# Self-attention scores of two key blocks folded into 128 places, and both triangles of the transposed probabilities taken out of the bank by VectorE

### Which function is being tuned?

```python
q = h @ wq_comp @ wq_up                      # 16 heads of 128
q = _rmsnorm(_apply_partial_rope(q, cos, sin), q_norm_w)
k = _rmsnorm(_apply_partial_rope(h @ wk, cos, sin), k_norm_w)
v = h @ wv
mask = (diff >= 0) & (diff < WIN)            # diff = i - j, WIN = 128
scores = jnp.einsum('bhtd,bsd->bhts', q, k) * scale
scores = jnp.where(mask[None, None], scores, -1e+30)
probs = jax.nn.softmax(jnp.concatenate([scores, sink], axis=-1), axis=-1)
attn = jnp.einsum('bhts,bsd->bhtd', probs[..., :t], v)
```

### What was edited?

In steps with two key blocks the scores are made without the mask. VectorE then copies, where the key's index is at most the query's, the own block's score over the neighbour's (`copy_predicated`, inside the PSUM bank), and the maximum, the exponentials, the scaling by GpSimd and the transposes work on 128 places a head. VectorE takes the transposed probabilities out of the bank twice, times a 0/1 triangle each: the own block's part and the neighbour's. These and the values stay fp32, one product a block in place of three. The transposed queries get a bank of their own, `ps_qT`.

```diff
-        window_r = sb("window_r", [P, 2 * P], F32R)
+        window_r = sb("window_r", [P, P], F32R)
...
+        own_place = window[:, 0:P].bitcast(U32).unsqueeze(1).to_broadcast([P, G1, P])
+        own_part = window[:, 2 * P:3 * P].unsqueeze(1).to_broadcast([P, G1, P])
+        prev_part = window[:, 3 * P:4 * P].unsqueeze(1).to_broadcast([P, G1, P])
...
-        v_hi = sb("v_hi", [P, TPB, P], F32R)
-        v_lo = sb("v_lo", [P, TPB, P], F32R)
+        v = sb("v", [P, TPB, P])
...
-        pT_hi = sb("pT_hi", [P, 2, G1 * P], F32R)
-        pT_lo = sb("pT_lo", [P, 2, G1 * P], F32R)
+        pT_own = sb("pT_own", [P, G1 * P])
+        pT_prev = sb("pT_prev", [P, G1 * P])
...
-        ps_pT = ps("ps_pT", (P, 2, 512))
+        ps_pT = ps("ps_pT")
+        ps_qT = ps("ps_qT")
...
 # ScalarE
-                        act.activation(p[:, c % 2, j, 0:w], ps_s[:, j, 0:w], ACT.Exp, scale=q_r[:, c % 4, j:j + 1],
+                        act.activation(p[:, c % 2, j, :], ps_s[:, j, 0:P], ACT.Exp, scale=q_r[:, c % 4, j:j + 1],
...
-                    act.activation(pT_hi[:, 0:n, :], ps_pT[:, 0:n, :], ACT.Copy).then_inc(pT_hi_ready, 1)
...
 # VectorE
-                    dve.tensor_reduce(out=s_max[:, c % 2, :], in_=ps_s[:, :, 0:w], axis=AXX, op=ALU.max).then_inc(s_max_ready, 1)
+                    if len(blocks(c // 4)) == 2:
+                        dve.copy_predicated(ps_s[:, :, 0:P], own_place, ps_s[:, :, P:2 * P]).then_inc(placed, 1)
+                        dve.wait_ge(placed, two_blocks(c + 1))
+                    dve.tensor_reduce(out=s_max[:, c % 2, :], in_=ps_s[:, :, 0:P], axis=AXX, op=ALU.max).then_inc(s_max_ready, 1)
...
+                if 0 <= c - 1 < STEPS:
+                    k = c - 1
+                    dve.wait_ge(pT_made, k + 1)
+                    if k:
+                        dve.wait_ge(a_made, k)
+                    dve.tensor_tensor(out=pT_own[:, :].rearrange("p (a b) -> p a b", a=G1), in0=ps_pT[:, :].rearrange("p (a b) -> p a b", a=G1),
+                                      in1=own_part, op=ALU.mult).then_inc(pT_own_ready, 1)
+                    if len(blocks(k // 4)) == 2:
+                        dve.tensor_tensor(out=pT_prev[:, :].rearrange("p (a b) -> p a b", a=G1), in0=ps_pT[:, :].rearrange("p (a b) -> p a b", a=G1),
+                                          in1=prev_part, op=ALU.mult).then_inc(pT_prev_ready, 1)
                 if 0 <= c + 2 < STEPS:
...
-                    dve.tensor_tensor(out=pT_lo[:, 0:n, :], in0=ps_pT[:, 0:n, :], in1=pT_hi[:, 0:n, :].bitcast(F32), op=ALU.subtract)\
-                        .then_inc(pT_lo_ready, 1)
...
 # GpSimd
-                    pool.tensor_tensor(out=p[:, c % 2, :, 0:w], in0=p[:, c % 2, :, 0:w],
-                                       in1=inv_den[:, c % 2, :].unsqueeze(2).to_broadcast([P, G1, w]), op=ALU.mult).then_inc(p_ready, 1)
+                    pool.tensor_tensor(out=p[:, c % 2, :, :], in0=p[:, c % 2, :, :],
+                                       in1=inv_den[:, c % 2, :].unsqueeze(2).to_broadcast([P, G1, P]), op=ALU.mult).then_inc(p_ready, 1)
...
 # TensorE
-                    for j in range(0, G1, 2):
-                        pe.matmul(ps_s[:, j:j + 2, 0:w], ident_r[:, :], window_r[:, 2 * P - w:].unsqueeze(1).to_broadcast([P, 2, w]),
-                                  start=True, stop=False)
+                    if len(blk) == 1:
+                        for j in range(0, G1, 2):
+                            pe.matmul(ps_s[:, j:j + 2, 0:w], ident_r[:, :], window_r[:, :].unsqueeze(1).to_broadcast([P, 2, w]),
+                                      start=True, stop=False)
...
-                    for kb, slot in enumerate(blk):
-                        last = three(ps_a[:, :], v_hi[:, slot, :], v_lo[:, slot, :], pT_hi[:, kb, :], pT_lo[:, kb, :],
-                                     kb == 0, kb == len(blk) - 1)
+                    last = pe.matmul(ps_a[:, :], v[:, blk[-1], :], pT_own[:, :], start=True, stop=len(blk) == 1)
+                    if len(blk) == 2:
+                        pe.wait_ge(pT_prev_ready, two_blocks(k + 1))
+                        last = pe.matmul(ps_a[:, :], v[:, blk[0], :], pT_prev[:, :], start=False, stop=True)
...
-                        last = pe.transpose(ps_front[:, j * P:(j + 1) * P], q[:, k % 2, j, :], ident[:, :])
+                        last = pe.transpose(ps_qT[:, j * P:(j + 1) * P], q[:, k % 2, j, :], ident[:, :])
...
-                        for kb in range(len(blocks(k // 4))):
-                            last = pe.transpose(ps_pT[:, kb, j * P:(j + 1) * P], p[:, k % 2, j, kb * P:(kb + 1) * P], ident[:, :])
+                        last = pe.transpose(ps_pT[:, j * P:(j + 1) * P], p[:, k % 2, j, :], ident[:, :])
...
-                    queries_read(c)
```

More of the change, by code:

```diff
@@ L15 @@
 U8 = mybir.dt.uint8
+U32 = mybir.dt.uint32
 ALU = mybir.AluOpType
@@ L138, in phase_self_attention @@
         rope = sb("rope", [P, TPB, 4, 32])
-        window = sb("window", [P, 2 * P])
-        window_r = sb("window_r", [P, 2 * P], F32R)
+        window = sb("window", [P, 4 * P])
+        window_r = sb("window_r", [P, P], F32R)
         sinks = sb("sinks", [P, H1])
@@ L163, in phase_self_attention @@
         work = sb("work", [P, 5 * 512])
-        p = work[:, 0:2048].rearrange("p (s j n) -> p s j n", s=2, j=G1)
+        p = work[:, 0:1024].rearrange("p (s j n) -> p s j n", s=2, j=G1)
+        own_place = window[:, 0:P].bitcast(U32).unsqueeze(1).to_broadcast([P, G1, P])
+        own_part = window[:, 2 * P:3 * P].unsqueeze(1).to_broadcast([P, G1, P])
+        prev_part = window[:, 3 * P:4 * P].unsqueeze(1).to_broadcast([P, G1, P])
         x1 = rows[:, 0:2, :]
@@ L222, in phase_self_attention @@
         hT_made, hT_hi_ready, hT_lo_ready = sem("hT_made"), sem("hT_hi_ready"), sem("hT_lo_ready")
-        proj_made, v_hi_ready, v_lo_ready, qck_ready = (
-            sem(n) for n in ("proj_made", "v_hi_ready", "v_lo_ready", "qck_ready"))
+        proj_made, v_ready, qck_ready = (
+            sem(n) for n in ("proj_made", "v_ready", "qck_ready"))
         k_ss_ready, k_eps_ready, k_r_ready, k_mul_ready, k_rope_ready, k_w_ready, k_hat_ready = (
@@ L235, in phase_self_attention @@
             sem(n) for n in ("sink_arg_ready", "sink_exp_ready", "exp_ready", "den_ready", "inv_ready", "p_ready"))
-        pT_made, pT_hi_ready, pT_lo_ready = sem("pT_made"), sem("pT_hi_ready"), sem("pT_lo_ready")
+        placed, pT_made, pT_own_ready, pT_prev_ready = (sem(n) for n in ("placed", "pT_made", "pT_own_ready", "pT_prev_ready"))
         a_made, aT_hi_ready, aT_lo_ready = sem("a_made"), sem("aT_hi_ready"), sem("aT_lo_ready")
@@ L252, in blocks, with two_blocks @@
             return [n4 - 1, n4] if n4 else [n4]
+        def two_blocks(k):
+            return SPB // 4 * 3 * (k // SPB) + max(0, k % SPB - GROUPS)
         def tile_of(c, ahead):
@@ L262, in merge_bank @@
         def merge_bank(m):
-            return (ps_s[:, 0:2, :], ps_s[:, 2:4, :], ps_pT[:, 0:1, :], ps_pT[:, 1:2, :])[m % 4].rearrange("p a n -> p (a n)")
+            return (ps_s[:, 0:2, :].rearrange("p a n -> p (a n)"), ps_s[:, 2:4, :].rearrange("p a n -> p (a n)"), ps_pT[:, :], ps_qT[:, :])[m % 4]
         parts = [(w.rearrange("(c p) n -> p c n", p=P), w_hi[:, :, j * P:j * P + P], w_lo[:, :, j * P:j * P + P])
@@ L379, in _ @@
             act.activation(ident_bf[:, :], ident[:, :], ACT.Copy).then_inc(round_ready, 1)
-            act.activation(window_r[:, :], window[:, :], ACT.Copy, scale=-1.0).then_inc(round_ready, 1)
+            act.activation(window_r[:, :], window[:, P:2 * P], ACT.Copy, scale=-1.0).then_inc(round_ready, 1)
             def split_part(m):
@@ L401, in _ @@
                         act.wait_ge(a_made, 4 * (t - 2))
-                    act.activation(v_hi[:, t % TPB, :], ps_front[:, 2 * P:3 * P], ACT.Copy).then_inc(v_hi_ready, 1)
+                    act.activation(v[:, t % TPB, :], ps_front[:, 2 * P:3 * P], ACT.Copy).then_inc(v_ready, 1)
                     act.wait_ge(qck_ready, t + 1)
@@ L432, in _ @@
                     act.wait_ge(qT_made, k + 1)
-                    act.activation(qT_hi[:, k % 2], ps_front[:, :].rearrange("p (a b) -> p a b", a=G1), ACT.Copy).then_inc(qT_hi_ready, 1)
+                    act.activation(qT_hi[:, k % 2], ps_qT[:, :].rearrange("p (a b) -> p a b", a=G1), ACT.Copy).then_inc(qT_hi_ready, 1)
                 if 0 <= c < STEPS:
-                    w = P * len(blocks(c // 4))
                     act.wait_ge(neg_max_ready, 4 * c + 4)
@@ L512, in _ @@
                 if t is not None:
-                    dve.wait_ge(v_hi_ready, t + 1)
-                    dve.tensor_tensor(out=v_lo[:, t % TPB, :], in0=ps_front[:, 2 * P:3 * P],
-                                      in1=v_hi[:, t % TPB, :].bitcast(F32), op=ALU.subtract).then_inc(v_lo_ready, 1)
                     dve.wait_ge(k_ss_ready, t + 1)
@@ L536, in _ @@
                 if 0 <= c < STEPS:
-                    w, g = P * len(blocks(c // 4)), c % 4
+                    g = c % 4
```

(48 more changed lines are left out.)

### Where does the old version spend its time?

One profiled execution on the slowest core, in us unless ns is written; L12 is line 12 of the kernel. 1 busy time (PEld: TensorE's weight loads), 2 busy tenths in 40 slices (PEclk: granted clock), 3 DMA queues, 4 the chain that ended last, 5 costly groups with the idle time before them and its releaser, 6 DMA issues. The chain is left out here.

```text
span 1711.0 us, 24872 instructions
## 1 busy us (share of the span) xinstructions
PE 1595.3 (93%) x7920; PEld 1134.1 (66%) x7920; DVE 1207.4 (71%) x2297; ACT 1285.2 (75%) x2084; POOL 1311.1 (77%) x1135
## 2 busy tenths in 40 slices
PE   8899999999999997998999999999999878999996
PEld 4578877888887884665666665666556435666664
DVE  2478788776776665777787778777777636776765
ACT  2356578887655553799999999999999946787875
POOL 0477777787777762689998999899899947888880
PEclk9999999999999999999999999999999989999999
DMA  7213234333300101511141114011200320010000
GB/s 253 93 64 78 96 108 123 107 106 111 105 13 7 38 7 39 154 31 35 31 129 39 34 35 126 20 34 35 66 19 25 142 111 1 26 36 28 25 20 25
DMA packets 57170, 110.14 MB, mean 64 GB/s; under 512 B 9229, under 2 KB 13709, under 8 KB 56657
## 3 DMA queue, kind: packets, MB, share of 16 engines
q1 hardware_dynamic: 55488, 107.64, 20.5%
q10 hardware_dynamic: 1552, 0.91, 0.2%
HBM read 71.10 MB, written 18.88 MB: 53 GB/s over the span
## 5 line engine op out<-in xcount | busy, mean ns | idle before, releaser
L1367 POOL TENSOR_TENSOR x_p_lo<-x_p,x_p_hi 128x1024 fp32r<-128x1024 f32 x256 | 606.0, 2392 | 80.4 <-ACT x_p_hi L1159 58.5
L1298 DVE TENSOR_REDUCE x_maxes<-x_ps_a 128x1 f32<-128x1024 f32 x252 | 307.6, 1221 | 143.6 <-PE x_ps_a L1452 140.8
L1130 ACT ACTIVATE x_p<-x_ps_b,x_any_valid 128x1024 f32<-128x1024 f32 x256 | 284.5, 1111 | 45.9 <-PE x_ps_b L1432 38.8
L1159 ACT ACTIVATE x_p_hi<-x_p 128x1024 fp32r<-128x1024 f32 x256 | 271.1, 1059 | 6.0
L1432 PE MATMUL x_ps_b<-x_Q,x_K 100*128 100x512 f32 x512 | 216.6, 504 | 25.9 <-ACT x_p L1130 23.3
L1485 PE MATMUL x_ps_o<-x_p_hi,x_V 128*96 128x512 f32 x512 | 208.7, 408 | 3.0 <-POOL x_p_lo L1367 3.0
L1486 PE MATMUL x_ps_o<-x_p_lo,x_V 128*96 128x512 f32 x512 | 202.3, 395 | 0.0
L1452 PE MATMUL x_ps_a<-x_K,x_Q 99*128 99x512 f32 x504 | 165.4, 409 | 7.4 <-DVE x_maxes L1298 4.7
L429 ACT ACTIVATE a_aT_hi<-a_ps_a 128x512 fp32r<-128x512 f32 x64 | 38.2, 597 | 176.8 <-PE a_ps_a L648 176.8
L1432 PEld LDWEIGHTS x_ps_b<-x_Q,x_K 100*128 100x128 f32 x512 | 86.7, 192 | 124.3 <-ACT x_p L1130 70.4
L441 ACT ACTIVATE a_work<-a_ps_s,a_neg_max,a_q_r 128x256 f32<-128x256 f32 (+1 forms) x256 | 134.6, 548 | 2.6 <-DVE a_neg_max L543 2.5
(11 more groups left out here) (258 smaller groups left out, 4224.6 us busy)
## 6 DMA issues: line engine op xcount, KB each, us to landing
shared<-in_L_ffn_w_gate SPq DMA_DIRECT2D x16, 512.0 KB, 4.4
shared<-in_L_ffn_w_up SPq DMA_DIRECT2D x16, 512.0 KB, 4.2
shared<-in_L_ffn_w_down SPq DMA_DIRECT2D x16, 512.0 KB, 4.1
shared<-in_ctx SPq DMA_DIRECT2D x8, 1024.0 KB, 7.6
x_scratch<-rows SPq DMA_DIRECT2D x31, 256.0 KB, 2.0
x_Q<-x_q_hi SPq DMA_DIRECT2D x112, 64.0 KB, 2.0
shared<-in_L_attn_out_w SPq DMA_DIRECT2D x6, 1024.0 KB, 8.4
ffn_quant<-shared SPq DMA_DIRECT2D x24, 256.0 KB, 4.6
```

What stands on the lines that cost most here:

```text
L1130: act.activation(p[:, v % 3, :, :], ps_b[:, :, :], ACT.Exp, scale=any_valid[:, b % 2:b % 2 + 1]).then_inc(exp_ready, 1)
L1159: act.activation(p_hi[:, r], p[:, v % 3], ACT.Copy).then_inc(hi_ready, 1)
L1298: dve.tensor_reduce(out=maxes[:, c % 2, 32 * r + 3:32 * r + 4], in_=scores_bank(n)[:, :, :], axis=mybir.AxisListType.XY, op=ALU.max).then_ ...
L1367: pool.tensor_tensor(out=p_lo[:, v % 3], in0=p[:, v % 3], in1=p_hi[:, r].bitcast(F32), op=ALU.subtract).then_inc(lo_ready, 1)
```

### How long did it take before?

| | |
|---|---|
| time, median of 3 | 1715.04 us (1712.78 to 1716.11) |
| profiled execution, its own time | 1712.88 us |
| its span | 1711.0 us |
| TensorE busy | 1595.3 us (93%) |
| VectorE busy | 1207.4 us (71%) |
| ScalarE busy | 1285.2 us (75%) |
| GpSimd busy | 1311.1 us (77%) |
| stretch 320 to 400 us: TensorE, VectorE, ScalarE, GpSimd | 77.53, 58.36, 65.94, 65.11 of 80 us |
| stretch 180 to 250 us: the same | 66.60, 57.16, 47.20, 53.84 of 70 us |
| four small VectorE operations after the maximum (L543) | 0.82 us |
| last output product of self-attention starts | 653.64 us |

### Faster or slower?

Run time went down by 2.6%.

The changed kernel takes 1669.69 us (median; 1667.56 to 1672.7) against 1714.86 us for the kernel before in the same job. The ratio is 0.9741 (95% interval 0.9726 to 0.9755): 2.6% faster, 45 us.

What follows compares the result with a forecast made beforehand. TensorE was taken to set self-attention's pace: 70 us (two-block steps) + 4 (one-block steps) + 20 (queries' bank) - 30 (wait for aT_lo) = 64 us off, less a few at the stage's start, giving 1653 us, range 1630 to 1678.

Steps and rivals of the forecast that it cites:

- TensorE sets the step, mask products and transposes are worth 0.9 us a step: Self-attention, two-block steps: TensorE sets the pace; dropping mask products saves 0.47 us, dropping four of eight transposes about 0.45 us.
- Two fp32 products cost 0.86 us together, so the values' sum gets 0.54 us cheaper: Probabilities times values, two-block steps: six fp32r products (1.4 us) become two fp32 ones at 0.43 us each, 0.54 us less.
- Front work stops waiting for the queries' low part, some 20 us: Queries' own bank: front work no longer waits for their low part, 9.0 us on one of three kinds, some 20 us in all.
- A new wait for aT_lo takes 30 us: Output products: TensorE newly waits 0.5 to 0.8 us for aT_lo in most steps without front work, 30 us in all.
- The predicated copy costs 0.7 us: VectorE, ahead of the maximum: copying 512 elements a partition in PSUM was assumed to cost 0.7 us, with no row pricing it.
- the way to a slower kernel, a copy of 2.5 us: Predicated copy costs some 2.5 us in PSUM, VectorE's step exceeds 9 us, time about 1725 us; chance of slower 0.03.
- ScalarE's and GpSimd's shorter work only adds slack: Self-attention steps: ScalarE loses 1.0 us and GpSimd 0.85 us of work a step, which only adds slack.

### Why was the prediction right, and where it was wrong?

The prediction gave 1653 us, 1630 to 1678; the kernel took 1669.7 us, 45 us less than before where 62 were forecast. The direction and the engine were right, the size of one term was wrong by 48 us, and two other terms hid about 32 of them.

**Main cause.** TensorE sets the pace of self-attention, and the change gives it less to do and less to wait for. In a step with two key blocks the mask products (0.46 us) and four of eight transposes (0.44 us) go, and the values' sum grows by 0.33 us (1.39 to 1.72 us): 0.57 us less, 27.4 us in 48 steps; the 16 steps with one block pay some 0.16 us each for the product, 2.6 us in all. The transposed queries' own bank ends the front work's waits for the queries' low part (front work makes the inputs of a coming tile): 27.1 us of TensorE's idle time between the first and the last maximum of the scores, and 33.2 us by starts, as the distances from the last product of the raw queries to the front work's first fall from 44.2 to 11.0 us. Against that, the distances up to the output products, which wait for aT_lo, the low part of the attention output, rise from 8.5 to 20.0 us, by 11.5 us. That makes 27.4 - 2.6 + 33.2 - 11.5 = 46.5 us, where 41.4 us were won between the first and the last maximum. The difference of 5 us lies in smaller waits, 2.6 us of it ahead of the products that make the raw queries and 3.2 us ahead of the scores of the first steps.

Two runs show both parts. With the mask products alone put back the kernel took 1691.8 us (22.1 us more, or 19.4 when worked out from the ratios to the kernel before; 48 x 0.47 = 22.6 were given back to TensorE). With the transposed queries alone put back in the shared bank it took 1702.8 us (33.1 us more, or 30.0 from the ratios; the distances up to the front work grew by 43.7 us and those up to the output products shrank by 10.6). The four transposes were not put back alone; their 0.44 us is read from the two traces.

**TensorE sets the step, mask products and transposes are worth 0.9 us a step: right.** Forecast 0.47 and 0.45 us, measured 0.46 and 0.44 us.

**Two fp32 products cost 0.86 us together, so the values' sum gets 0.54 us cheaper: wrong, and this is the step that failed.** One product of 512 columns costs 0.86 us, so the sum gets 0.33 us dearer. The mistake was in reading a row: seven records of 0.43 us were taken for seven products, while an fp32 product leaves two records. The trace of the kernel before could have told: the record spacing was read from the merging of the query weights, which issues 48 products for twelve heads and shows 96 records. It made 0.87 us a step in 48 steps and 0.42 us in 16, 48 us of TensorE's time. With each fp32 product replaced by fp32r work of 0.47 us, close to the 0.43 us assumed (low parts left out), the kernel took 1653.1 us, the very number forecast. The microsecond is luck, as the next two steps show; that the time falls by 17 us of the 44 us taken from TensorE, the rest going into waits, is not. The Trainium skill, in "FP8 and Floating Point Precision", section "TensorE Precision Notes", states that true FP32 takes four passes through the array. At the granted clock of 1.00, 2.4 GHz, four passes of 512 columns would be 0.85 us, an estimate by that page; the trace agrees with 0.86 us.

**Front work stops waiting for the queries' low part, some 20 us: right in kind, too small.** The forecast scaled up the idle time of one of three kinds of front work, 9.0 us. All three came to 27.1 us of idle time and cost 33.2 us by starts, since idle time is counted from the end of a record that outlasts the next start.

**A new wait for aT_lo takes 30 us: right in kind, too large.** It was 12.5 us of idle time, 10.0 us more than before, and 11.5 us more by starts, since the dearer product lets TensorE arrive later and gives VectorE's chain time. With the cheap product the same wait was 28.2 us of idle time. So the forecast saved 48 us too much, and against that counted 18 us too much for this wait and 13 us too little for the bank. The wait's error follows from the product's; that the bank's error went the same way is luck. That VectorE's chain ends just in time is shown by the predicated copy done twice: 20.8 us more, where a bound VectorE would have cost 35 us and slack nothing.

**The predicated copy costs 0.7 us: right** (0.696 us); the way to a slower kernel, a copy of 2.5 us, did not open.

**ScalarE's and GpSimd's shorter work only adds slack: wrong for the first 40 steps.** With some 1 us a step put back on each, the kernel took 1691.7 us, 22.0 us more. The steps 0 to 39 paid 19.1 us of it, the last 23 steps 0.9 us. In the first 24 steps VectorE also sums the feed-forward weights, and in steps 16 to 39 ScalarE scales them. In the first 24 steps TensorE's distances up to the transposes of the probabilities, which GpSimd scales, grew by 5.7 us and those up to the output products by 3.1 us; the trace shows GpSimd standing 1.64 us in such a step until VectorE, busy with that sum, has the inverse denominator. In steps 24 to 39 the distances up to the output products grew by 7.0 us: VectorE stood 17.7 us for ScalarE's scaling, against 6.6 us in the changed kernel, and makes aT_lo behind it. How the cost divides between the work added to ScalarE and that added to GpSimd was not tried. Without the relief TensorE would not have run at its own pace in these 40 steps. The prediction's sum did not miss the time by this, since it had counted TensorE's gain as won in all steps; it missed the condition.

**Not foreseen: a transfer's delay came to the front.** In steps 16 to 39 only 0.44 us a step were won. ScalarE waits there for a store of the quantised weights (16 us of waits, 7.6 us in the kernel before) before it can scale the next ones into one of two buffers. The store waited for is issued only after ScalarE's previous scaling, since a load that needs this scaling stands ahead of it in SyncE's order; in the longest wait the scaling ended at 218.95 us, the store began at 220.30 and landed 9.8 us later. This loop does not get shorter when TensorE's step does. With four store buffers in place of two, and nothing else changed, the kernel took 1664.4 us, 5.3 us less, and those steps 197.1 us in place of 205.7.

### What carries over to other kernels?

Count the records of a group against the instructions in the code before dividing a stretch by them; then price products by the distance of starts of whole instructions, and price waits in the same way, as idle time between records comes out too small. When two terms of a sum press on the same point (work of the pacing engine, and the wait it runs into), they are one estimate: an error in the first shifts the second against it. An engine with idle time on average may have none in the stretch where it also carries side work, so judge slack stretch by stretch, and look for waits on transfers whose length does not shrink with the step, and for what is issued ahead of them.

### What did the runs show of the hardware that was not expected?

An fp32 product with 512 columns leaves two records of 592 ns and takes 0.86 us from start to start, against 0.23 us for an fp32r product of the same size, so three fp32r terms (0.69 us) are cheaper on TensorE than one fp32 product. A predicated copy of 512 elements a partition from PSUM to PSUM under a broadcast mask in SBUF takes 0.70 us, the same as a plain maximum over them (0.69 us). Around the values' fp32 products TensorE's weight loads show about 0.24 us of idle time each that is named "issue" (23.0 us in 96 cases, ahead of both records of the neighbour's products); the distance between starts stays at 0.43 us a record, 0.86 us a product. The waits of the front work, 27.1 us of idle time between records in 42 cases, cost 33.2 us by the starts of TensorE's products. Of the 24 stores of 256 KB in the changed kernel the first 22 took 4.0 to 9.8 us from issue to landing; the last two, issued after the last load of raw weights, took 2.0 and 2.3 us.
